# Relative-position network moved behind the first conditioner; loads and conditioner steps in another order

**Trace summary.** How to read it: one execution, slowest core, us unless ns; L and a number is a source line. 1 busy time by engine, 2 the same in 40 slices (tenths; PEclk the granted TensorE clock), 3 DMA queues, 4 the chain that set the end, 5 groups by cost and what they waited for, 6 DMA issues and landing times.

```text
span 662.4 us, 13642 instructions
## 1 busy us (share of the span) xinstructions
PE 569.4 (86%) x4700; PEld 368.9 (56%) x4700; DVE 492.6 (74%) x1265; ACT 397.0 (60%) x726; POOL 120.4 (18%) x135
## 2 busy tenths in 40 slices
PE   3894994998979999989988877787999987979996
PEld 2441772566437777753664456555777763436564
DVE  3879554737178999987871568557999988779998
ACT  6644663366468888749344455337888863357773
POOL 0002767536000000074352403100000000000000
PEclk9995797899899999989877889967999998989999
DMA  8603221000031211100000000001211011011100
GB/s 331 245 23 103 49 46 53 1 0 1 1 107 34 65 33 65 32 0 1 1 1 1 0 1 0 1 4 33 65 34 64 5 56 48 1 29 49 41 32 33
DMA packets 10932, 28.00 MB, mean 42 GB/s; under 512 B 1936, under 2 KB 4624, under 8 KB 10624
## 3 DMA queue, kind: packets, MB, share of 16 engines
q1 hardware_dynamic: 9776, 24.22, 10.7%
q0 software_dynamic: 960, 1.97, 1.2%
q10 hardware_dynamic: 144, 1.15, 0.5%
HBM read 25.23 MB, written 2.10 MB: 41 GB/s over the span
## 4 chain that ended last, share of the span: by engine, by line
PE 61%; DVE 21%; issue 7%; ACT 5%; POOL 4%; DMA 2%; DVEq 0%; POOLq 0%; ACTq 0%; SPq 0%
PE psum L725 8%; PE psum L727 8%; PE psum L726 8%; PE psum L821 5%; PE psum L823 5%; PE psum L822 5%; PE psum L1028 5%; PE psum L883 3%; PE psum L738 2%; PE psum L995 2%; DVE nxt L1410 2%; DVE oT L1754 1%; POOL gate_wtd L649 1%; PE psum L1143 1%; POOL h L663 1%
## 5 line engine op out<-in xcount | busy, mean ns | idle before, releaser
L821 PE MATMUL psum<-w_hi,h_hi 128*128 128x128 f16 x640 | 115.7, 220 | 1.5 <-DVE nxt L1410 1.3
L823 PE MATMUL psum<-w_hi,h_lo 128*128 128x128 f16 x640 | 115.7, 220 | 0.0
L822 PE MATMUL psum<-w_lo,h_hi 128*128 128x128 f16 x640 | 115.7, 220 | 0.0
L725 PE MATMUL psum<-in_hi,w_hi 128*128 128x512 f16 x264 | 102.6, 389 | 4.5 <-DVE w_lo L1375 2.7
L726 PE MATMUL psum<-in_lo,w_hi 128*128 128x512 f16 x264 | 102.6, 388 | 0.0
L727 PE MATMUL psum<-in_hi,w_lo 128*128 128x512 f16 x264 | 102.2, 387 | 0.0
L1385 DVE TENSOR_TENSOR h_lo<-h,h_hi 128x512 f16<-128x512 f32 x128 | 86.5, 689 | 9.9 <-ACT h L1995 6.7
L1995 ACT ACTIVATE h<-psum,w_bias 128x512 f32<-128x512 f32 x128 | 86.4, 683 | 2.7 <-PE psum L727 1.7
L821 PEld LDWEIGHTS psum<-w_hi,h_hi 128*128 128x128 f16 x640 | 62.8, 98 | 20.8 <-issue 3.8
L822 PEld LDWEIGHTS psum<-w_lo,h_hi 128*128 128x128 f16 x640 | 62.8, 98 | 17.0 <-issue 0.3
L823 PEld LDWEIGHTS psum<-w_hi,h_lo 128*128 128x128 f16 x640 | 62.8, 98 | 0.0
(11 more groups left out here) (278 smaller groups left out, 1205.7 us busy)
## 6 DMA issues: line engine op xcount, KB each, us to landing
w_stage<-in_ffn_w SPq DMA_DIRECT2D x16, 514.5 KB, 3.5
w_stage<-in_ffn_w SPq DMA_DIRECT2D x8, 386.5 KB, 3.1
q<-in_ffn_w SPq DMA_DIRECT2D x6, 512.0 KB, 12.8
w_stage<-in_cond_w SPq DMA_DIRECT2D x2, 960.0 KB, 6.4
att_w<-in_att_w SPq DMA_DIRECT2D x1, 1120.0 KB, 10.8
att_w<-in_att_w ACTq DMA_DIRECT2D x1, 1120.0 KB, 5.0
vbd<-in_ffn_w SPq DMA_DIRECT2D x2, 512.0 KB, 16.0
small<-in_small SPq DMA_DIRECT2D x1, 578.0 KB, 3.6
```

Source lines behind the costliest of these rows:

```text
L725: mm(out, w[0], x[0], start=start, stop=False)
L821: mm(out, hi, w_hi[:, w0:w0 + P], start=c == 0 and t == 0, stop=False)
L822: mm(out, hi, w_lo[:, w0:w0 + P], start=False, stop=False)
L823: last = mm(out, lo, w_hi[:, w0:w0 + P], start=False, stop=c == C - 1 and t == 3)
```

**Timings so far.**

| what | value |
|---|---|
| time, median of 3 runs | 661.76 us (657.68 to 664.21) |
| profiled execution, its own time | 664.22 us |
| its span in the trace | 662.4 us |
| mean granted TensorE clock | 0.924 |
| TensorE matmul busy | 569.4 us (86%) |
| VectorE busy | 492.6 us (74%) |
| ScalarE busy | 397.0 us (60%) |
| GpSimd busy | 120.4 us (18%) |
| chain that ended last | PE 61%, DVE 21%, issue 7%, ACT 5%, POOL 4%, DMA 2% |

**Reference program.**

```python
def _L0_cond_ref(hidden_states, g, wt, wg, w_gate, w_up, w_down, sw_gate, sw_up, sw_down):
    x = hidden_states.reshape(-1, h)
    logits = (x @ wt.T + jnp.repeat(g @ wg.T, s, axis=0) / GE_TEMP) / (1.0 + 1.0 / GE_TEMP)
    scores = jax.nn.softmax(logits, axis=-1)
    topk_w, topk_idx = jax.lax.top_k(scores, 2)
    topk_w = topk_w / (topk_w.sum(-1, keepdims=True) + 1e-20)
    gp = _leaky(jnp.einsum('th,ehm->etm', x, w_gate))
    up = jnp.einsum('th,ehm->etm', x, w_up)
    y_all = jnp.einsum('etm,emh->eth', gp * up, w_down)
    y_sel = y_all[topk_idx, jnp.arange(T)[:, None], :]
    y = (y_sel * topk_w[..., None]).sum(1).reshape(b, s, h)
    p = _leaky(hidden_states @ sw_gate) * (hidden_states @ sw_up) @ sw_down
    return y + p

def rel_pos_bias(n, w0, b0, g0, w1, b1, g1, w2, b2, dtype):      # n = 32, 16 heads
    pos = jnp.arange(-n + 1, n, dtype=dtype)[:, None]            # 63 positions
    h = jax.nn.silu(ln(pos @ w0 + b0, g0))
    h = jax.nn.silu(ln(h @ w1 + b1, g1))
    h = h @ w2 + b2
    idx = jnp.arange(n)[:, None] - jnp.arange(n)[None, :] + n - 1
    return jnp.transpose(h[idx], (2, 0, 1))                      # 16 x 32 x 32

x = x + _L0_ffn_ref(_L0_cond_ref(x, cond_64, ...), ...)          # ffn: eight experts, top 1
...
x = x + _L2_ffn_ref(_L2_cond_ref(x, ...), ...)                   # attention with rel_pos_bias
```

**Change tried.**

- The load of `rows` is split: the five vectors of the network go to 64 partitions first, the rest goes behind the identity and selection matrices. The conditioner's weights are loaded in two parts, and ScalarE waits for each part by itself.
- The network's first layer stays ahead of the conditioner on VectorE and ScalarE. Its turn, the second layer and the table are put between and behind the conditioner's steps.
- The table is one matmul of 63 columns in place of 32 matmuls. Its 16x63 result is stored with each row repeated 32 times at a pitch of 64, and read back at a pitch of 63 from offset 31, so that every row of the table begins one position earlier in the result.
- Inside the conditioner the first products are computed before the routing weights, the first down product comes earlier, the eight spreads are done two at a time over steps 3 to 6, where they were done over steps 2 to 4, and `weigh` is a function of its own.
- Two float32 matmuls over 256 columns, whose result nothing reads, follow the condition logits on TensorE.

```diff
@@ -74,7 +74,7 @@
 COND_PARTS = [(0, 2), (2, COND_CHUNKS)]
-COND_SPREAD = {2: (0, 3), 3: (3, 6), 4: (6, 8)}
+COND_SPREAD = {3: (0, 2), 4: (2, 4), 5: (4, 6), 6: (6, 8)}
@@ -344,7 +344,7 @@
         sums = nxt[:, :].rearrange("p (t d) -> p t d", d=P)
-        relT = oT[0:16, 0:TOK]
+        relT = nxt[0:16, 0:63]
         psum = ctx.enter_context(nc.psum_tensor("psum", [P, 8, HALF], F32))
@@ -364,14 +364,17 @@
-        cond_logits = sm("relw1").rearrange("p (l n) -> p l n", l=2)
+        first_logits = kbd[:, 832:960].rearrange("p (l n) -> p l n", l=2)
+        kept_logits = sm("relw1").rearrange("p (l n) -> p l n", l=2)
...
         ident = sm("ident")
-        relb_dram = nc.dram_tensor("relb_scratch", [16, SEQ * SEQ], F32)
+        relb_dram = nc.dram_tensor("relb_scratch", [16, SEQ * 64], F32)
@@ -509,15 +512,21 @@
                     free_staging(sp, st, slot)
-                sp.dma_start(w_stage[:, 0:COND_COLS], dram[f"{st}_w"]).then_inc(S[st]["w_dma0"], 16)
+                for k, (lo, hi) in enumerate(COND_PARTS):
+                    cols = slice(3 * P * lo, 3 * P * hi)
+                    sp.dma_start(w_stage[:, cols], dram[f"{st}_w"][:, cols]).then_inc(S[st][f"w_dma{k}"], 16)
...
             sp.dma_start(small[:, :], dram["small"]).then_inc(c_small, 16)
-            sp.dma_start(rows[:, :], dram["rows"].broadcast_to([P, N_ROWS])).then_inc(c_rows, 16)
+            table_rows = 5 * P
+            sp.dma_start(rows[0:64, 0:table_rows], dram["rows"][:, 0:table_rows].broadcast_to([64, table_rows]))\
+                .then_inc(c_relr, 16)
             sp.dma_start(resid[:, :], dram["xT"]).then_inc(c_x, 16)
...
             sp.dma_start(ident16[:, :], dram["ident16"]).then_inc(c_sel, 16)
+            sp.dma_start(rows[:, table_rows:N_ROWS],
+                         dram["rows"][:, table_rows:N_ROWS].broadcast_to([P, N_ROWS - table_rows])).then_inc(c_rows, 16)
             sp.dma_start(brow[:, :, :, :].rearrange("p l g k -> p (l g k)"), dram["brow"]).then_inc(c_brow, 16)
@@ -532,13 +541,14 @@
-                sp.wait_ge(rel_s["sb"], 2)
-                sp.dma_start(relb_dram.ap(), relT[:, :]).then_inc(c_relw, 16)
+                sp.wait_ge(rel_s["sb"], 1)
+                sp.dma_start(relb_dram.ap().rearrange("c (i m) -> c i m", m=64)[:, :, 0:63],
+                             relT.unsqueeze(1).broadcast_to([16, SEQ, 63])).then_inc(c_relw, 16)
                 sp.wait_ge(c_relw, 16)
                 sp.wait_ge(c_brow, 16)
-                table = relb_dram.ap().rearrange("(h g) (i k) -> h i g k", h=4, i=SEQ)
+                table = relb_dram.ap()[:, 31:31 + 63 * SEQ].rearrange("(h g) (i m) -> h i g m", h=4, m=63)
                 for h in range(4):
-                    sp.dma_start(brow[32 * h:32 * h + 32, 1, :, 0:SEQ], table[h]).then_inc(c_relr, 16)
+                    sp.dma_start(brow[32 * h:32 * h + 32, 1, :, 0:SEQ], table[h][:, :, 0:SEQ]).then_inc(c_relr, 16)
             def load_first(st):
@@ -618,7 +628,7 @@
                 if layer == 2:
-                    pool.wait_ge(c_relr, 64)
+                    pool.wait_ge(c_relr, 80)
                     if "att1" in stages:
@@ -884,28 +894,32 @@
                 router(st)
-                if with_table:
-                    relative_turn()
                 pe.wait_ge(*s.at("w_split0", 1))
...
                 if with_table:
-                    relative_table()
+                    relative_hidden()
+                pe.wait_ge(*s.at("w_split0", 2))
+                up(2)
+                pe.wait_ge(*s.at("down_w", 1))
+                down(0)
                 transpose_weights(st)
-                for k in range(2, steps + COND_LAG):
-                    if k == 4:
-                        pe.wait_ge(*s.at("w_split0", 2))
+                if with_table:
+                    relative_product()
+                for k in range(3, steps + COND_LAG):
                     if k < steps:
...
                     if k in COND_SPREAD:
+                        if with_table and k == min(COND_SPREAD):
+                            pe.wait_ge(rel_s["sq"], 3)
                         first, end = COND_SPREAD[k]
                         spread(st, first, end - first)
-                    if k == COND_LAG:
-                        pe.wait_ge(*s.at("down_w", 1))
-                        if with_table:
-                            pe.wait_ge(rel_s["sb"], 2)
-                    if k >= COND_LAG:
+                    if k > COND_LAG:
                         down(k - COND_LAG)
+                    if with_table and k == steps - 1:
+                        relative_turn()
+                if with_table:
+                    relative_table()
@@ -1146,9 +1160,12 @@
                 pe.wait_ge(rel_s["h0"], 1)
-                pe.transpose(psum[:, 0, 0:63], rel[0:63, 0, :], sm("ident", 0, 63, 63)).then_inc(rel_s["t0"], 1)
+                pe.transpose(psum[:, 6, 0:63], rel[0:63, 0, :], sm("ident", 0, 63, 63)).then_inc(rel_s["t0"], 1)
+            def relative_product():
                 pe.wait_ge(rel_s["t0s"], 1)
-                mm(psum[0:63, 1, 0:P], rel[:, 1, 0:63], sm("relw1"), start=True, stop=True).then_inc(rel_s["m1"], 1)
+                mm(psum[0:63, 6, P:2 * P], rel[:, 1, 0:63], sm("relw1"), start=True, stop=True)\
+                    .then_inc(rel_s["m1"], 1)
@@ -1156,13 +1173,7 @@
                 pe.wait_ge(rel_s["t1s"], 1)
-                for part in range(2):
-                    for i in range(16):
-                        q = 16 * part + i
-                        last = mm(psum[0:16, 4 + part, i * SEQ:(i + 1) * SEQ], sm("relw2"),
-                                  rel[:, 3, 31 - q:63 - q], start=True, stop=True)
-                last.then_inc(rel_s["m2"], 1)
+                mm(psum[0:16, 3, 0:63], sm("relw2"), rel[:, 3, 0:63], start=True, stop=True).then_inc(rel_s["m2"], 1)
@@ -1190,6 +1201,8 @@
                 last.then_inc(s["inverse"], 1)
+                if use_rel:
+                    pe.wait_ge(rel_s["sb"], 1)
                 bridge(3, 9)
@@ -1248,8 +1261,8 @@
             condition_logits()
-            if use_rel:
-                relative_hidden()
+            for _ in range(2):
+                mm(psum[:, 6, 0:256], ident, small[:, 0:256], start=True, stop=True)
             for st in stages:
@@ -1488,18 +1498,19 @@
                     stt(h32[:, r, :], up, WSCALE ** -2, gate, ALU.mult, ALU.mult).then_inc(s["prod"], 1)
-                    if chunk:
-                        dve.wait_ge(*s.at("prod", k + 1))
-                        dve.wait_ge(*s.at("spread_sb", 2 * (chunk - 1) + half + 1))
-                        tt(h32[:, r, :], h32[:, r, :], wide[:, chunk - 1, half * HALF:(half + 1) * HALF], ALU.mult)\
-                            .then_inc(s["weighed"], 1)
-                if not prepared:
-                    cond_input(st)
+                def weigh(k):
+                    r, chunk, half = k % RING, k // 2, k % 2
+                    dve.wait_ge(*s.at("prod", k + 1))
+                    dve.wait_ge(*s.at("spread_sb", 2 * (chunk - 1) + half + 1))
+                    tt(h32[:, r, :], h32[:, r, :], wide[:, chunk - 1, half * HALF:(half + 1) * HALF], ALU.mult)\
+                        .then_inc(s["weighed"], 1)
+                cond_input(st)
                 if prepared:
...
                     for l in range(2):
-                        chain.done(ts(cond_logits[:, l, :].rearrange("p (t e) -> p t e", e=8),
+                        chain.done(ts(first_logits[:, l, :].rearrange("p (t e) -> p t e", e=8),
                                       psum[:, 3, 0:128].rearrange("p (t l e) -> p t l e", l=2, e=8)[:, :, l, :],
@@ -1508,11 +1519,26 @@
                 router_mask(st)
+                product(0)
+                if prepared:
+                    relative_turned(0)
                 router_weights(st)
-                product(0)
+                product(1)
+                if prepared:
+                    relative_statistics(1)
                 router_copy(st)
-                for k in range(1, 2 * COND_CHUNKS):
+                product(2)
+                product(3)
+                weigh(2)
+                weigh(3)
+                for k in range(4, 2 * COND_CHUNKS):
                     product(k)
+                    weigh(k)
+                    if prepared and k == 7:
+                        relative_norm(1)
+                if prepared:
+                    relative_turned(1)
+                    chain.step(dve.tensor_copy(kept_logits, first_logits))
@@ -1720,29 +1746,30 @@
-            def relative_layer(k):
-                n = 63
-                a, m, q, r0 = rel[0:n, 4, :], mv[0:n, 0, :], sq8[0:n, 0:1], rstd[0:n, 0:1]
-                g_name, b_name = (("relg0", "relb0"), ("relg1", "relb1"))[k]
+            n_rel = 63
+            rel_x, rel_mv = rel[0:n_rel, 4, :], mv[0:n_rel, 0, :]
+            def relative_statistics(k):
                 if k == 0:
```

(88 more changed lines are left out.)

**Effect.** Run time went down by 0.69%.

| | before | after |
|---|---|---|
| median of 20 runs | 662.14 us (657.51 to 668.11) | 657.52 us (652.00 to 663.66) |
| ratio, 95% interval | | 0.9931 (0.9908 to 0.9953) |
| profiled execution, its span | 664.22 us, 662.4 us | 656.96 us, 655.2 us |
| mean granted TensorE clock of that execution | 0.924 | 0.927 |

What follows compares the result with a forecast made beforehand. The prediction took a serial chain over VectorE and ScalarE to bound the kernel up to the first products. Conditioner 5.7 us earlier, less 0.2 us on ScalarE, gave 5.5 us off 661.76: 656.3 us, range 652.0 to 660.5 us.

Steps and rivals of the forecast that it cites:

- the first product comes 6.2 us earlier: Start of the conditioner: first product near 11.2 us instead of 17.38 us, from the second layer and two waits.
- 3.8 us for the second layer: Ahead of the first product: VectorE's second-layer work, 12.56 to 16.34 us, leaves that stretch, 3.8 us.
- 2.4 us for two waits: Ahead of the first product: VectorE's waits for `rows` (1.37 us) and turned hidden rows (1.43 us), less the smaller load's need.
- the fifth step (it called it the fourth) comes 7 us earlier: Inside the conditioner: products ahead of the routing weights bring the stretch from 31.10 us about 7 us forward.
- 1.3 us on the rest of the conditioner: Up to the last down product: second layer's statistics and norm on VectorE, plus three spreads moving in, cost 1.3 us.
- the conditioner ends 5.7 us earlier: End of the conditioner, last down product at 47.05 us before: expected 5.7 us earlier.
- 0.2 us more: Routed stage behind the conditioner: 0.2 us more on ScalarE for the table.
- the strongest way to a slower kernel: SyncE's queue: table's store and four reads delay the token rows by 11 us, giving 667 us; slower by over 1%: 0.06.

**Why the prediction was right, and where one of its terms was not.**

The prediction was 656.3 us, 5.5 us off, within 1%. The time became 657.52 us, and the ratio says 4.6 us off (3.1 to 6.1). The range given, 652.0 to 660.5 us, holds the time with or without the loss described in the last point, so the time alone does not show that a term was missing. Point by point:

- **It said that a serial chain over VectorE and ScalarE bounds the start, and that the first product comes 6.2 us earlier: 3.8 us for the second layer, 2.4 us for two waits.** It came 6.07 us earlier (17.38 to 11.31 us): VectorE starts 0.83 us earlier on the smaller load, the stretch from there to the input's split is 1.56 us shorter, as the wait for the turned rows is out of it, and the stretch from the split to the first product 3.68 us shorter. With the network put back ahead of the conditioner, and TensorE free for its turn, the first product started at 16.30 us. From VectorE's first operation of the network to the first product it was then 10.88 us, as in the kernel before (10.84 us), against 5.60 us in the changed kernel. So 5.2 of the 6.07 us are the network's place and 0.8 us the load; the weights in two parts show no gain of their own. The load's share is not steady: VectorE started on it between 5.42 and 6.57 us in six executions with that load, and at 6.54 us before.
- **It said that the fifth step (it called it the fourth) comes 7 us earlier, as the first products no longer stand behind the routing weights.** It came 7.63 us earlier, 31.10 to 23.47 us. With the old order alone put back, the fifth step started 14.76 us behind the first product in place of 12.16 us, and first product to last down product took 31.32 us in place of 29.59 us, some 0.4 us of it for one of the network's matmuls that came ahead of the third step in that kernel.
- **It put 1.3 us on the rest of the conditioner, for the network's work between the steps and for three spreads that move in.** The stretch from the fifth step to the last down product grew from 15.95 to 17.44 us, by 1.49 us. Four spreads moved in, not three (six of eight lie in it, where two did), 0.86 us of TensorE; the count was wrong, the size nearly right. Over the whole conditioner the network between the steps costs some 2 us: 27.45 us without it, 29.59 us with it, and 29.36 us with it when the two extra float32 matmuls, whose result nothing reads, are left out, as they are in the kernel without it. That is about what the new order gives (27.45 us against 29.65 us before). So the conditioner is as long as before and merely starts earlier. Not all of these 2.2 us need be the order's: the 32 small matmuls of the table, 2.05 us of TensorE ahead of the third step before, are one matmul in both. Put back alone, the old order cost 1.7 us; the remaining 0.5 us no run separates.
- **It said that the conditioner ends 5.7 us earlier.** It ended 6.14 us earlier (47.05 to 40.91 us).
- **It said that the routed stage follows the conditioner with 0.2 us more, and that SyncE clears its queue in time. This term failed.** It had named that queue as the strongest way to a slower kernel, and then gave it nothing in the sum. SyncE issues nothing while it waits for the table's store to land (3.67 us), and then issues four reads (1.76 us), two loads of the next stage (0.85 us) and two late expert loads (0.90 us), all ahead of the token rows. The queue was clear nearly in time: the rows were issued at 49.13 us, 1.38 us behind the start of the VectorE operations that make them (47.75 us), against 0.71 us before (54.53 and 53.82 us), so 0.7 us late. With the 2.5 us to landing of the kernel before, they would have landed ahead of 54.28 us. But they went out just behind 2 MB of loads, and landed after 7.2 us. The first gather waited for them until 57.36 us, while VectorE had its row numbers at 54.28 us. With the table's store moved behind the token rows these landed after 2.6 us, and from the last down product to the results took 61.7 us, as before (61.8 us), in place of 63.6 us: 1.8 us. The 0.2 us for the table on ScalarE do not show in the 61.7 us. What the forecast had wrong is the way in which the queue costs: it asked when the rows are issued, and the loss was in their landing behind loads that the wait had held back.

In sum 6.1 us were won by the end of the conditioner and 1.8 us lost in the queue, 4.3 us at the end of the routed stage. The forecast's terms for the same stretch were 5.7 us won and 0.2 us lost; that its time came out within 1.2 us is in part luck, as it undersized the gain by 0.4 us.

The main cause of the faster kernel is the shorter way to the first product (6.07 us), together with an order in which the first products stand ahead of the routing weights and which makes up for the network's work between the steps: with the old order put back the conditioner ended at 43.02 us in place of 40.91 us, 1.7 us of it for the order and 0.4 us for a later start. The network's move alone gives little on balance: with the network put back ahead, and the extra matmuls out, the results were read back 3.1 us earlier than before, 1.1 us of it at the first product, where the load landed early, and 2.2 us inside the conditioner, from the order and the one-matmul table, less 0.2 us behind it. Moving the network gave 1.2 us more: 5.0 us at the first product, less 2.1 us in the steps and 1.6 us behind the last down product (63.6 against 62.0 us).

The Trainium skill's page "DMA: Bandwidth & Descriptors", section "Issuing engines are not separate DMA queues", says that all DMAs run on the same 16 DMA engines and interleave, whichever engine issued them. This case's trace fits it in so far as the token rows' landing grew from 2.5 to 7.2 us when loads were ahead of them; here SyncE issued both, and an issue of the rows from another engine was not tried.

What stays open: the span behind the routed stage differed by 2.9 us between the two profiled executions (553.6 and 550.7 us) with as many instructions on every engine, and by up to 4.9 us among all seven (548.7 us with the network ahead and the extra matmuls out). The mean granted clock of that stretch was 0.93 in the two, and 0.94 in the two shortest. The profiled execution alone would have said 7.3 us. The whole times do not order the variants as the first 105 us do: the changed kernel without the two extra matmuls, equal to it up to 104.6 us, measured 654.79 us in 4 runs (ratio to before 0.984, interval 0.979 to 0.990). Whether these matmuls cost something later on is not shown.

**What to carry to other kernels.**

When work is moved out of the way of the start, follow what its result triggers: a store that waits for it, and all that stands behind that store in the same queue. SyncE issued in program order here, so a wait for a late result belongs behind the issues that the critical path needs. It is not enough that those issues come in time: loads that the wait has held back then move beside them. Putting the awaited store ahead of the held-back loads was not tried. A chain across several engines is shortened by its waits as well as by its work, so count the wait that a moved step caused upstream, as with the turned rows here. Loads land at different times from one execution to the next, so compare stretches that begin behind a load, not times from the start.

**What the runs showed of the hardware.**

- The half rate at the start does not show in the granted clock. In the changed kernel the windows from 10 to 12 and from 12 to 15 us both read 1.00, while matmuls over 512 columns started 0.42 us apart up to 12.56 us (1.2 GHz) and 0.22 us apart from 12.87 us on (2.4 GHz). The windows view (us, busy of PE, PEld, DVE, ACT, POOL, granted clock, DMA share, GB/s):

```profile
10.00:12.00 2.00, 2.00 (x28) 1.17 (x28) 1.74 (x10) 1.96 (x4) 0.00 (x0) 1.00 1.06 385
12.00:15.00 3.00, 2.96 (x12) 1.12 (x10) 2.90 (x27) 2.94 (x6) 0.00 (x0) 1.00 1.06 417
```

  The Trainium skill's page "TensorE: Matmul & The Clock Gate", section "Part 1: The HAM clock gate (the "warmup" mystery)", says that the default state is throttled and that activity releases it. The traces agree in so far as in all seven executions the first matmuls over 512 columns ran at the 1.2 GHz spacing and later ones at the 2.4 GHz spacing. The moment of the rise is not steady: with the two extra float32 matmuls, and TensorE busy nearly without a break from about 5 us on, it came at about 12.6 us in the changed kernel, 14.0 us with the table's store moved behind the token rows and 14.8 us with the conditioner's old order; without those two matmuls at about 15 us; in the kernel before, with TensorE idle 1.31 us ahead of its first product, at about 22 us.
- A store of 126 KB in pieces of 252 bytes from 16 partitions took 3.7 us to land while little else moved, and 6.2 us while loads were under way (in the kernel with the network ahead and no extra matmuls). The store of the kernel before, 64 KB, took 1.9 us. The pitch makes the table one matmul of 0.28 us in place of 32 that took 2.05 us; the DMA pays for it, and in the changed kernel SyncE's queue stood still for the longer landing.
